# Mixture-of-experts results: accumulating indirect writes into the output in place of a staged second pass

**Profiler page.** One profiled execution on the slowest core, in us unless ns is written; L12 is line 12 of the kernel. 1 busy time (PEld: TensorE's weight loads), 2 busy tenths in 40 slices (PEclk: granted clock), 3 DMA queues, 4 the chain that ended last, 5 costly groups with the idle time before them and its releaser, 6 DMA issues.

```text
span 930.3 us, 21972 instructions
## 1 busy us (share of the span) xinstructions
PE 648.0 (70%) x6162; PEld 560.1 (60%) x6162; DVE 558.4 (60%) x1876; ACT 400.6 (43%) x997; POOL 501.2 (54%) x626
## 2 busy tenths in 40 slices
PE   3999999999999999994000000007999999999900
PEld 2777777777777777773000000007999999999900
DVE  4576676666676666765822222244666676766668
ACT  1566566666666666664000000004555555555500
POOL 2555555555555555562077777782555555556510
PEclk9999999999999999997555555557999999999955
DMA  3001110111111292000011111112222222222279
GB/s 93 6 24 39 40 60 8 56 37 60 37 60 37 62 271 66 2 2 2 3 54 51 52 53 51 54 43 58 76 74 79 76 78 74 77 76 79 60 240 313
DMA packets 71586, 62.44 MB, mean 67 GB/s; under 512 B 16514, under 2 KB 65156, under 8 KB 71556
## 3 DMA queue, kind: packets, MB, share of 16 engines
q1 hardware_dynamic: 43680, 30.20, 11.4%
q0 software_dynamic: 8704, 17.91, 6.0%
q10 hardware_dynamic: 19172, 13.98, 4.8%
HBM read 30.46 MB, written 31.60 MB: 67 GB/s over the span
## 4 chain that ended last, share of the span: by engine, by line
PE 60%; issue 15%; DVE 11%; POOL 8%; DMA 2%; DVEq 2%; ACT 1%; POOLq 0%; SPq 0%
PE pair_ps L1134 14%; POOL routed L477 8%; PE s_ps L982 4%; PE s_ps L1123 4%; PE s_ps L1125 4%; PE s_ps L1124 4%; PE s_ps L970 4%; PE pair_ps L992 4%; PE av_ps L1008 3%; PE misc_ps L1074 3%; PE misc_ps L1058 2%; PE misc_ps L1033 2%; PE av_ps L1005 2%; DVE xs L932 2%; PE misc_ps L1040 2%
## 5 line engine op out<-in xcount | busy, mean ns | idle before, releaser
L489 POOL DMA_INDIRECT expert_out<-late,row_now x144 | 142.2, 987 | 117.0 <-DVE late L906 94.0
L477 POOL DMA_INDIRECT routed<-late,slot_now x128 | 127.2, 994 | 68.4 <-issue 36.0
L1110 PE MATMUL misc_ps<-ident,late 128*128 128x128 f32 x144 | 28.3, 279 | 184.5 <-DMA late<-routed 183.5
L430 POOL TENSOR_TENSOR rstd<-mean_var,half_power 128x2 f32 (+1 forms) x69 | 48.3, 700 | 186.9 <-DVE mean_var L708 186.9
L614 ACT ACTIVATE late<-s_ps,late 128x256 f32<-128x256 f32 x288 | 113.0, 475 | 75.7 <-PE s_ps L1125 75.7
L1134 PE MATMUL pair_ps<-late 128*128 128x128 f32 x1152 | 140.0, 275 | 0.0
L1134 PEld LDWEIGHTS pair_ps<-late 128*128 128x128 f32 x1152 | 134.8, 192 | 0.1
L1110 PEld LDWEIGHTS misc_ps<-ident,late 128*128 128x128 f32 x144 | 18.3, 144 | 185.8 <-issue 185.8
L605 ACT ACTIVATE xgT<-misc_ps 128x256 fp32r<-128x256 f32 x72 | 27.7, 385 | 223.6 <-PE misc_ps L1110 223.6
L656 DVE TENSOR_REDUCE mx<-s_ps 128x8 fp32r<-128x616 f32 x128 | 102.2, 798 | 34.0 <-PE s_ps L970 31.4
L533 ACT ACTIVATE pt<-pair_ps 128x512 f32<-128x512 f32 x128 | 76.5, 597 | 65.1 <-PE pair_ps L992 65.0
(11 more groups left out here) (151 smaller groups left out, 1576.2 us busy)
## 6 DMA issues: line engine op xcount, KB each, us to landing
routed<-empty ACTq DMA_DIRECT2D x12, 774.0 KB, 4.6
late<-routed SPq DMA_DIRECT2D x72, 129.0 KB, 2.1
late<-expert_out SPq DMA_DIRECT2D x16, 512.0 KB, 6.0
xs<-in_x SPq DMA_DIRECT2D x8, 512.0 KB, 4.0
arena<-in_L_ffn_W SPq DMA_DIRECT2D x2, 2048.0 KB, 11.2
out_x<-xs ACTq DMA_DIRECT2D x16, 256.0 KB, 6.1
expert_out<-late,row_now POOLq DMA_INDIRECT x144
arena<-in_L_ffn_W SPq DMA_DIRECT2D x4, 512.0 KB, 6.2
```

The lines of the kernel that those rows point to most:

```text
L477: nc.gpsimd.indirect_dma_start(out=routed, out_offset=bass.IndirectOffsetOnAxis(ap=slot_now[:, u, c:c + 1], axis=0), in_=nrow[:, u, c, :], ...
L489: nc.gpsimd.indirect_dma_start(out=expert_out, out_offset=bass.IndirectOffsetOnAxis(ap=row_now[:, u, s_:s_ + 1], axis=0), in_=yb[:, u, s_, ...
```

**Starting point.**

- time, median of 3 runs: 934.6 us (933.78 to 934.64)
- profiled execution, own time / span: 932.02 / 930.3 us
- busy PE, DVE, ACT, POOL: 70%, 60%, 43%, 54%
- dispatch writes (GpSimd): 128 of 994 ns, one each 1.26 us, the last starts at 627.24 us
- results' writes (GpSimd): 144 of 987 ns, the last starts at 886.42 us
- weights (five DVE operations): 0.2 + 0.2 + 0.55 + 0.3 + 0.3 us
- PE busy tenths, 40 slices: `3999999999999999994000000007999999999900`

**Task.**

```python
x = x + tanh(g_xattn) * xattn(layernorm(x), ctx, ctx, ...)          # x2 below
h_in = layernorm(x)
gate = softmax(h_in @ Wg + bg)
topk_scores, topk_idx = top_k(gate, 2)
topk_scores = topk_scores / (sum(topk_scores, -1) + 1e-8)
output = 0
for e in range(8):
    y = gelu(h_in @ W1[e] + b1[e]) @ W2[e] + b2[e]                  # 128 -> 512 -> 128
    output = output + y * combine_w[..., e:e+1]                     # 0 unless e is chosen
x = x + tanh(g_ffn) * output
```

**Change tried.** The output is first filled with x2, on SyncE's queue, as blocks of it are ready. A routed row now carries the token's number and its weight (130 columns for 129), so the weights are computed ahead of the dispatch. ScalarE multiplies each tile's results in place by the rows' weights, and GpSimd's indirect writes add the rows to the output in DRAM. Padding rows carry a number out of bounds and are dropped by a bounds check. Two rows of one token belong to different experts; so a tile waits for the tile before it only where the expert changes (and among the first four), and otherwise for the tile three back, by a count from a table that VectorE makes and GpSimd loads. `expert_out`, its readback and the second pass are gone. The core of the diff:

```diff
+            for n in range(LOADS):
+                sp.wait_ge(x2_done, (n + 1) * XB)
+                sp.dma_start(out[n * XB:(n + 1) * XB].rearrange("b p d -> p b d"),
+                             xs[:, n * XB:(n + 1) * XB, :]).then_inc(x2_out, 16)
...
-            def load_picked(c, u):
-                if not isinstance(c, int):
-                    sp.wait_ge(res_done, (c - (PICKS - 1)) * RB)
-                sp.dma_start(picked[:, u], expert_out[bass.ds(c * (RB * T * 2), RB * T * 2), :].rearrange(
-                    "(b t c) d -> t b (c d)", b=RB, c=2)).then_inc(picked_in[u], 16)
...
+                    make(nc.gpsimd.iota(empty[:, :, :, D].bitcast(I32), pattern=[[0, 2], [0, SUB]],
+                                        base=B * T, channel_multiplier=0))
+                    make(nc.gpsimd.iota(due[:, :], pattern=[[16 * SUB, TILES // 2], [16 * SUB, 2]], base=-32, channel_multiplier=0,
+                                        allow_small_or_imprecise_dtypes=True))
...
-                    pool.wait_ge(y_done, k + 1)
-                    nc.gpsimd.sem_inc(pool_passed)
-                    for s_ in range(SUB):
-                        nc.gpsimd.indirect_dma_start(
-                            out=expert_out, out_offset=bass.IndirectOffsetOnAxis(ap=row_now[:, u, s_:s_ + 1], axis=0),
-                            in_=yb[:, u, s_, :], in_offset=None).then_inc(y_out[u], 16)
+            def add_results(k, u):
+                pool.wait_ge(row_now_done, k + 1)
+                pool.wait_ge(y_weighted, k + 1)
+                if not isinstance(k, int):
+                    count = pool.value_load(due_count[0:1, bass.ds(k, 1)], min_val=16 * SUB, max_val=16 * SUB * TILES)
+                    pool.wait_ge(y_out[1 - u], count)
+                elif k >= 1:
+                    pool.wait_ge(y_out[1 - u], 16 * SUB * ((k + 1) // 2))
+                nc.gpsimd.sem_inc(pool_passed)
+                for s_ in range(SUB):
+                    nc.gpsimd.indirect_dma_start(
+                        out=out_rows, out_offset=bass.IndirectOffsetOnAxis(ap=row_now[:, u, s_, 0:1], axis=0),
+                        in_=yb[:, u, s_, :], in_offset=None, bounds_check=B * T - 1, oob_is_err=False,
+                        compute_op=ALU.add).then_inc(y_out[u], 16)
+
+            pool.wait_ge(x2_out, 16 * LOADS)
+            pool.wait_ge(table_done, 1)
...
+                if has_tile(k, 2):                                   # ScalarE, end of a tile step
+                    act.wait_ge(y_done, k - 1)
+                    for s_ in range(SUB):
+                        last = nc.scalar.activation(yb[:, u, s_, :], yb[:, u, s_, :], ACT.Copy,
+                                                    scale=row_now[:, u, s_, 1:2].bitcast(F32))
+                    last.then_inc(y_weighted, 1)
...
+            link(nc.vector.tensor_tensor(row_stat[:, :], top[:, :, 0], top[:, :, 1], ALU.add))      # moved up,
+            link(nc.vector.tensor_scalar(row_stat[:, :], row_stat[:, :], 1e-8, None, ALU.add))      # ahead of
+            link(nc.vector.reciprocal(row_stat[:, :], row_stat[:, :]))                              # the dispatch
+            link(nc.vector.tensor_tensor(weight[:, :, :], top[:, :, 0:2],
+                                         row_stat[:, :].unsqueeze(2).broadcast_to([T, B, 2]), ALU.mult))
+            link(nc.vector.tensor_scalar(weight[:, :, :], weight[:, :, :], gate[:, 1:2], None, ALU.mult))
...
+                nc.vector.tensor_copy(nrow[:, u, :, D + 1], weight[:, b, :]).then_inc(row_done, 1)
...
+            link(nc.vector.memset(due_now[:, 0:1], 0.0))
+            link(nc.vector.tensor_tensor(due_now[:, 1:TILES], tile_f[:, 1:TILES], tile_f[:, 0:TILES - 1], ALU.is_gt))
+            link(nc.vector.tensor_scalar(due_now[:, :], due_now[:, :], float(16 * SUB), None, ALU.mult))
+            link(nc.vector.tensor_tensor(due_now[:, :], due_now[:, :], due[:, :], ALU.add))
+            link(nc.vector.tensor_copy(due_count[:, :], due_now[:, :]))
...
-            with dve.Fori(0, B // RB // PICKS) as i:
-                for u in range(PICKS):
-                    c = i * PICKS + u
-                    dve.wait_ge(picked_in[u], i * 16 + 16)
-                    for w in range(2):
-                        done = res_chain if w == 0 else res_done
-                        for j in range(RB):
-                            b = c * RB + j
-                            if w == 1:
-                                dve.wait_ge(res_chain, b + 1)
-                            nc.vector.scalar_tensor_tensor(
-                                out=xs[:, b, :], in0=picked[:, u, j, w * D:(w + 1) * D], scalar=weight[:, b, w:w + 1],
-                                in1=xs[:, b, :], op0=ALU.mult, op1=ALU.add).then_inc(done, 1)
```

More of the change, by code:

```diff
@@ L47, in flamingo @@
     ROWS_DEEP = 4
-    RB = 4
-    PICKS = 4
+    RW = D + 2
     O_B1 = F
@@ L57, in flamingo @@
     with es:
-        routed = nc.dram_tensor("routed", (TILES * TILE, D + 1), F32, kind="Internal").ap()
-        expert_out = nc.dram_tensor("expert_out", (2 * B * T + 2 * TILE, D), F32, kind="Internal").ap()
+        routed = nc.dram_tensor("routed", (TILES * TILE, RW), F32, kind="Internal").ap()
+        out_rows = out.rearrange("b t d -> (b t) d")
         def sb(name, shape, dt=F32):
@@ L141, in flamingo @@
         tile_expert = sb("tile_expert", [1, TILES], I32)
[L142 to L145, removed]
+        empty = sb("empty", [128, 2, SUB, RW])
+        token = sb("token", [T, B], I32)
+        row_first = sb("row_first", [128, 2, SUB, 2], I32)
+        row_now = sb("row_now", [128, 2, SUB, 2], I32)
+        due = sb("due", [1, TILES])
+        due_now = sb("due_now", [1, TILES])
+        due_count = sb("due_count", [1, TILES], I32)
         slot_now = sb("slot_now", [T, ROWS_DEEP, 2], I32)
@@ L156, in part @@
             return view.rearrange("p (a b c) -> p a b c", b=dims[1], c=dims[2])
-        O_XG = max(2 * BUNDLE + 2 * FC * TILE, PICKS * RB * 2 * D)
-        O_YB = O_XG + 2 * SUB * (D + 1)
+        O_XG = 2 * BUNDLE + 2 * FC * TILE
+        O_YB = O_XG + 2 * SUB * RW
         O_NROW = O_YB + 2 * SUB * D
-        late = sb("late", [128, O_NROW + ROWS_DEEP * 2 * (D + 1)])
+        late = sb("late", [128, O_NROW + ROWS_DEEP * 2 * RW])
         v_pairs = late[:, 0:2 * CB * HALF * CT].rearrange("p (u b j c) -> p u b j c", u=2, b=CB, j=HALF)
@@ L164, in flamingo @@
         hT = part(late, 2 * BUNDLE, 2, FC, TILE)
-        picked = part(late, 0, PICKS, RB, 2 * D)
-        xg = part(late, O_XG, 2, SUB, D + 1)
+        xg = part(late, O_XG, 2, SUB, RW)
         yb = part(late, O_YB, 2, SUB, D)
-        nrow = part(late, O_NROW, ROWS_DEEP, 2, D + 1)
+        nrow = part(late, O_NROW, ROWS_DEEP, 2, RW)
         w1_now = sb("w1_now", [128, 2, F], F32R)
@@ L254, in flamingo @@
         y_done = sem("y_done")
+        y_weighted = sem("y_weighted")
+        x2_out = sem("x2_out")
         y_out = [sem(f"y_out{u}") for u in range(2)]
@@ L257, in flamingo @@
         row_now_done = sem("row_now_done")
[L258 to L261, removed]
         block = es.enter_context(nc.Block())
@@ L269, in flamingo @@
         LAST_STEP = B + 5
-        ALL_CONSTS = 15
+        ALL_CONSTS = 16
         TURNS = (B - XB) // XB - 1
@@ L416, in routing_consts @@
                 if k == 2:
-                    make(nc.gpsimd.iota(result_row[:, :, :], pattern=[[2 * T, B], [1, 2]], base=0,
-                                        channel_multiplier=2))
+                    make(nc.gpsimd.iota(token[:, :], pattern=[[T, B]], base=0, channel_multiplier=1))
                     make(nc.gpsimd.memset(empty[:, :, :, :], 0.0))
                 if k == 3:
-                    make(nc.gpsimd.iota(empty[:, :, :, D].bitcast(I32), pattern=[[TILE, 2], [1, SUB]],
-                                        base=2 * B * T, channel_multiplier=SUB))
+                    make(nc.gpsimd.iota(empty[:, :, :, D].bitcast(I32), pattern=[[0, 2], [0, SUB]],
+                                        base=B * T, channel_multiplier=0))
+                    make(nc.gpsimd.iota(due[:, :], pattern=[[16 * SUB, TILES // 2], [16 * SUB, 2]], base=-32, channel_multiplier=0,
+                                        allow_small_or_imprecise_dtypes=True))
             def step(k, u, turn):
@@ L473, in _ @@
                     b = i * ROWS_DEEP + u
-                    pool.wait_ge(row_done, b * 3 + 3)
+                    pool.wait_ge(row_done, b * 4 + 4)
                     nc.gpsimd.sem_inc(pool_passed)
@@ L479, in _ @@
                             in_=nrow[:, u, c, :], in_offset=None).then_inc(scattered[u], 16)
-            with pool.Fori(0, TILES // 2) as i:
-                for u in range(2):
-                    k = i * 2 + u
-                    pool.wait_ge(row_now_done, k + 1)
-                    pool.wait_ge(y_done, k + 1)
-                    nc.gpsimd.sem_inc(pool_passed)
-                    for s_ in range(SUB):
-                        nc.gpsimd.indirect_dma_start(
```

(28 more changed lines are left out.)

**After the run.** The kernel now needs 2.7% more time.

| | us | ratio to before (95%) |
|---|---|---|
| before | 934.5 | |
| after | 958.31 (957.82 to 959.04) | 1.0269 (1.0252 to 1.0285) |

The change makes the kernel 2.7% slower. The page of the kernel after: span, the chain's shares by line, and GpSimd's two groups of indirect writes (busy, mean ns of one | idle time before).

What follows compares the result with a forecast made beforehand. TensorE was taken to set the expert stage's pace, one tile each 3.44 us. The sum was 934.6 - 41.6 + 2 + 1.5 + 6 = 902.5 us; the prediction was 902 us, between 893 and 930.

Steps and rivals of the forecast that it cites:

- What left the path: After the last indirect write lands: loading results back, weighting and storing them disappear, all on the path, 41.6 us.
- the read that such a write must do: Behind the last tile: the read an accumulating write needs, priced by no profile row, taken as 0.7 us.
- What came ahead of the loop: Ahead of the dispatch: the weights' five DVE operations join the path, about 2 us with their gaps.
- the step that failed: Expert loop: buffer reuse after 6.88 us expected to be overdrawn a little; with some ten waits, estimated 6 us.
- the reserve of 0.6 us: Result buffer's round in the expert loop: about 0.6 us of 6.88 left for a slower accumulating write.
- waits for a neighbouring tile: Expert loop: some ten waits for the tile before, three at the start and seven at expert changes, within 6 us.
- the count's load: Result buffer's round in the expert loop: loading the count adds perhaps 0.3 us.
- the strongest way to slower: GpSimd in the expert loop: each accumulating write instruction 0.6 us longer, 4.0 us per tile against 3.44; slower overall 0.11.
- the slower case: GpSimd at 4.0 us per tile: 72 tiles give back 40 us, about 937 us; slower overall 0.11.

**Why the prediction was wrong.**

The main cause of the slowdown is that an indirect write that accumulates occupies GpSimd for 1.60 us instead of 0.99. Two such writes with their gaps of 0.30 us need 3.8 us of GpSimd a tile, and TensorE needs 3.44. The same longer writes stretch the round of a result buffer, which is written out, must land, and is filled and weighted again, beyond the time of two tiles. So the pace of the expert stage passed from TensorE to the way out of SBUF. Put into the kernel before, accumulation alone cost 28.7 us; taken out of the changed kernel, with all else left as it was, it gave back 52.0 us and the kernel was 2.9% faster than before (906.3 us).

**What left the path.** Forecast: 41.6 us of readback, weighting and storing behind the last landing. This held: counted from the last write's start, 43.9 us became 4.4, that is 39.5 us less, with the longer landing of an accumulating write already in it. For the read that such a write must do, 0.7 us had been taken; from issue to landing the accumulating writes took 3.2 us and the plain ones of the dispatch 2.3 (medians), 0.9 us more, of which the longer instruction is 0.6.

**What came ahead of the loop.** Forecast: 2 us for the weights ahead of the dispatch, and 0.75 us of ScalarE behind the last tile. The dispatch began 2.2 us later (464.44 us against 462.29) and the first result write 2.4 us later. This held as far as single profiles tell: in the three experiments on the changed kernel the first write came another 2.2 to 2.7 us later, and the cause of that stays open.

**The loop: the step that failed.** A result buffer is used again after two tiles, 6.88 us, and the forecast added up 6.25 us for its round. It took the reserve of 0.6 us to be "overdrawn a little" and gave 6 us for the whole loop, waits for a neighbouring tile included. The loop took 63.7 us more. With these waits taken out one round measured 7.95 us, term by term:

| part of a buffer's round, us | forecast | measured |
|---|---|---|
| start of the first write after the result is ready, with the count's load | 1.1 | 1.56 |
| two writes on GpSimd | 2.3 | 3.43 |
| landing after the second write's end | 1.3 | 1.72 |
| next result: addition and weighting | 1.55 | 1.24 |
| sum | 6.25 | 7.95 |

The round was the right place to look, and its largest error is the two writes: the forecast summed them at their plain length and kept 0.6 us for a lengthening that measured 1.1. Over the whole loop a round took 8.06 us, 1.2 us more than two tiles of TensorE; in 36 rounds that is about 42 us, and the loop without waits was 43.8 us longer than before. The longer instruction did stand in the prediction, as the strongest way to slower, at 0.6 us each, and that was its size (0.99 to 1.60). But its size was put neither into the round nor into the sum, and its chance was set too low. The runs split the 63.7 us, with the loop counted from the first write to the last:

| kernel | loop, us | more, us |
|---|---|---|
| before | 244.4 | |
| before, with accumulating writes alone | 273.1 | 28.7 |
| changed, no tile waits for its neighbour, no count is loaded | 273.5 | 0.4 |
| changed, no tile waits for its neighbour, the count is loaded | 288.2 | 14.7 |
| changed | 308.1 | 19.9 |

The weighting on ScalarE and the bounds check add nothing (0.4 us) where GpSimd sets the pace, that is, without the count's load. With the load the weighting is part of the round that sets it; the kernel without the weighting was not run.

**The sum for the slower case.** If accumulating lengthened a write on GpSimd by 0.6 us, the prediction expected 937 us, with 4.0 us of GpSimd a tile: 2.5 us for two plain writes, 1.2 for their lengthening, 0.3 for the count's load. With the waits for a neighbouring tile taken away the kernel indeed took 940.25 us, at 4.03 us a tile. That it came so near is in part luck: GpSimd's own work is 3.8 us a tile, and the last 0.2 came from the buffer's round. The 18 us that are missing to the measured 958.3 are the ten waits, three at the start and one at each of seven changes of expert, about 1.8 us each. They had been priced as if the loop could work them off. With plain writes it nearly can: there the same waits, 2.0 to 2.5 us each on GpSimd, cost the loop at most 8.9 us in all, close to the 6 that were forecast. With accumulating writes neither GpSimd nor the buffer's round has time to give.

**The count's load.** Forecast: perhaps 0.3 us in a buffer's round. Without it, and the wait on it that was always met there, the kernel took 15.0 us less, 0.44 us for each of the loop's 34 turns of two tiles. With it a tile's first write started 1.63 us after the weighting, without it 1.15 us (medians). It costs time because it stands in the round, which with it takes 8.06 us, while GpSimd's four writes need about 7.6. The gap of 0.8 us ahead of about every second tile is that difference: both buffers wait their whole round, and one of them becomes ready when GpSimd has just finished, the other later. In the kernel without waits for a neighbour the gap even passes from one buffer's tiles to the other's within the run.

**Whether the waits could go.** The Trainium skill says in "DMA: Bandwidth & Descriptors", in its section "Rules for kernel authors", that an accumulating DMA reads its destination and writes it later, with nothing holding the bytes between, and that one should wait for the earlier DMA's semaphore. No run here shows a lost addition: the runs without these waits wrote to rows that no two tiles share.

**What to carry to other kernels.**

A write that GpSimd issues is also work of GpSimd: before changing its kind in a loop, take the duration of one such instruction and put it into two sums, the issuing engine's full time a turn and the round of each buffer that the instruction frees. Compare both with the engine that sets the pace. Here 0.9 us of slack on GpSimd a tile would not carry 2 x 0.6 us, and 0.6 us of reserve in a buffer's round would not carry them either. Once such slack is used up, price everything else on that way again, since waits and register loads that were hidden become part of the pace; here they took the loop's loss from 28.7 to 63.7 us. Whether a third result buffer would have helped was not tried; GpSimd's 3.8 us a tile would still stand against 3.44.

**What the runs showed of the hardware.**

The length of an indirect write of 128 rows of 512 bytes depends on whether it adds: 0.96 to 0.98 us plain, 1.55 us accumulating (medians; the means are 0.99 to 1.03 and 1.60), in every run alike, with and without a bounds check. It is not a wait behind earlier writes: the first accumulating write of the loop, with none ahead of it for 14 us, took 1.61 us. The packets change too. The DMA queue of GpSimd in the changed kernel with plain writes, and then in the kernel after (packets, MB, share of 16 engines):

```profile
q0 software_dynamic: 8704, 16.93, 5.5%
```

```profile
q0 software_dynamic: 24832, 16.94, 12.4%
```

All 272 indirect writes of the plain kernel make 8704 packets, 32 each. With the dispatch's 128 writes at 32, the 144 accumulating ones make (24832 - 4096) / 144 = 144 packets each, for the same bytes, and the queue's share of the DMA engines more than doubles. That share stays far from full; the packets' effect on the time was not tried apart from the instruction's length. The Trainium skill says in "GPSIMD Engine Reference", section 4, that GpSimd's cores generate a DMA's descriptors in software; the longer instruction agrees with more such work, but no run here shows what the cores do in that time.
